# A graph convolution: row tiles for the first edge product, the self-connection moved into the loop's flushes, the first rows pipelined, base loads moved

**Profiler page.** The page is one execution under the profiler, slowest core; times in us unless marked ns, Lnnn a source line. Parts: engine busy times, 40 slices in busy tenths (PEclk is TensorE's granted clock), DMA queues, the critical chain, the costliest instruction groups (busy, mean ns, idle before and its releaser), DMA issues.

```text
span 528.2 us, 13114 instructions
## 1 busy us (share of the span) xinstructions
PE 509.2 (96%) x3791; PEld 451.0 (85%) x3791; DVE 373.0 (71%) x1165; ACT 261.0 (49%) x708; POOL 384.7 (73%) x409
## 2 busy tenths in 40 slices
PE   7798999999999999999999999999999999999997
PEld 6777888888888988889898898888888878888885
DVE  8956876777668677676686777767767577567666
ACT  8675526436355265364453652644635535436422
POOL 7674777777777777777777777777777777777771
PEclk8878999999999999999999999999999999999999
DMA  9841223231232232322312322223223123223221
GB/s 245 239 131 31 52 62 79 60 83 51 59 80 55 55 84 57 82 54 55 84 50 60 79 55 68 72 57 82 54 55 84 50 60 80 54 56 83 52 57 35
DMA packets 28447, 38.82 MB, mean 73 GB/s; under 512 B 7550, under 2 KB 19710, under 8 KB 28438
## 3 DMA queue, kind: packets, MB, share of 16 engines
q0 software_dynamic: 12896, 26.44, 19.6%
q1 hardware_dynamic: 15541, 12.27, 8.0%
HBM read 35.21 MB, written 3.47 MB: 73 GB/s over the span
## 4 chain that ended last, share of the span: by engine, by line
PE 68%; POOL 14%; issue 6%; DVE 5%; DMA 3%; DVEq 1%; POOLq 0%; ACT 0%; SPq 0%; ACTq 0%
POOL y_src L373 14%; PE w_ps L881 13%; PE fc_ps L876 13%; PE agg_ps L951 12%; PE agg_ps L947 11%; PE win_ps L925 10%; PE flush_ps L915 3%; PE agg_ps L964 2%; DMA out_sb<-x_dram 2%; DMA y_src<-y_table,idx_now 1%; PE agg_ps L962 1%; PE flush_ps L910 1%; DVE xn L549 1%; DVE prod L752 1%; PE w_ps L835 1%
## 5 line engine op out<-in xcount | busy, mean ns | idle before, releaser
L373 POOL DMA_INDIRECT y_src<-y_table,idx_now x387 | 366.3, 946 | 127.2 <-issue 110.6
L464 ACT ACTIVATE h_sb<-fc_ps 128x512 f32<-128x512 f32 x105 | 62.7, 597 | 210.4 <-PE fc_ps L876 210.4
L630 DVE SCALAR_TENSOR_TENSOR sel<-agg_ps,dst_rel,ea_sb 128x168 f32<-128x168 f32 x416 | 134.4, 386 | 7.4 <-DVE prod L776 3.9
L925 PEld LDWEIGHTS win_ps<-xn,hot 128*128 128x128 f32 x650 | 85.9, 194 | 37.7 <-issue 37.7
L881 PE MATMUL w_ps<-c_sb,h_sb 128*128 128x128 f32 x840 | 112.6, 277 | 2.0 <-DVE out_sb L655 2.0
L876 PE MATMUL fc_ps<-len_sb,fc_sb 128*128 (+1 forms) x212 | 109.2, 597 | 0.6 <-issue 0.6
L428 ACT ACTIVATE hot<-src_sb,c_sb 128x128 f32<-128x128 int32 x330 | 105.0, 390 | 9.0 <-PE win_ps L925 8.9
L881 PEld LDWEIGHTS w_ps<-c_sb,h_sb 128*128 128x128 f32 x840 | 102.3, 192 | 2.6 <-issue 2.6
L749 DVE TENSOR_TENSOR prod<-w_ps,y_src 128x256 f32<-128x256 f32 x91 | 38.6, 425 | 91.7 <-DMA y_src<-y_table,idx_now 46.3
L951 PE MATMUL agg_ps<-sel,prod 128*128 128x126 f32 x728 | 103.4, 285 | 0.0
L947 PEld LDWEIGHTS agg_ps<-sel,prod 128*128 128x128 f32 x728 | 89.5, 192 | 15.3 <-issue 13.1
(11 more groups left out here) (104 smaller groups left out, 328.5 us busy)
## 6 DMA issues: line engine op xcount, KB each, us to landing
y_src<-y_table,idx_now POOLq DMA_INDIRECT x387
len_sb<-lengths_dram SPq DMA_DIRECT2D x14, 256.0 KB
out_dram<-out_sb SPq DMA_DIRECT2D x13, 128.0 KB, 1.9
y_table<-xn SPq DMA_DIRECT2D x6, 256.0 KB, 3.7
src_sb<-src_rows_dram SPq DMA_DIRECT2D x14, 64.0 KB
out_sb<-x_dram SPq DMA_DIRECT2D x1, 832.0 KB, 8.2
ea_sb<-edge_at_dram SPq DMA_DIRECT2D x1, 832.0 KB, 4.8
out_sb<-x_dram SPq DMA_DIRECT2D x1, 512.0 KB, 5.3
```

The costliest lines, as they stand in the source:

```text
L373: pool.indirect_dma_start(y_src[:, slot, t, 0:FEAT], None, y_table[:, :], bass.IndirectOffsetOnAxis(idx_now[:, slot, t:t + 1], 0),).then_i ...
L464: nc.scalar.activation(h_sb[:, i, :], fc1_ps[i][:, :], ACT.Silu, scale=C_FC1).then_inc(silu_done, 1)
L630: last = nc.vector.scalar_tensor_tensor(sel[:, i, t, :, :], places.unsqueeze(1).to_broadcast([P, NK, WIN]), dst_rel[:, bass.ds(col + t, 1) ...
L925: last = nc.tensor.matmul(rows_ps, hot[:, g % 2, (c - lo) * P:(c - lo + 1) * P], y_sb[:, c, :], start=(c == 0), stop=(c == CHUNKS - 1))
```

**Old kernel.**

- three runs: 528.9 to 530.97 us, median 530.29 us
- profiled execution: 530.34 us, its span 528.2 us
- busy: PE, PEld: 509.2 us (96%), 451.0 us (85%)
- busy: DVE, ACT, POOL: 373.0 us (71%), 261.0 us (49%), 384.7 us (73%)
- `fc1` on PE (L876), two instructions each: 212 instructions, 109.2 us
- gathers on POOL (L373): 387 instructions, 366.3 us, mean 946 ns, idle before them 127.2 us

**Task.**

```python
h = jnp.maximum(_layernorm(x, axis=-1), 0.0)          # x: 3125 nodes x 128
x = x + gnn(h, node_vec1, src, dst, edge_attr_4, edge_attr_10, ...)

# gnn, for 53125 edges sorted by dst; _fctp is a linear map per irrep, times the node's attribute
s0, s1 = _fctp(x0, x1, node_attr, W_sc0, W_sc1)       # self-connection
y0, y1 = _fctp(x0, x1, node_attr, W_l10, W_l11)
hid = silu(edge_length_embedded @ W_fc1 / sqrt(10))   # 10 -> 100
w = hid @ W_fc2 / sqrt(100)                           # 100 -> 128: w1 w2 w3 w4
x0s, x1s = y0[edge_src], y1[edge_src]
mid0a = w1 * x0s * ea0
mid0b = w4 * einsum('eum,em->eu', x1s, ea1) / sqrt(3)
mid1a = (w2 * x0s)[:, :, None] * ea1[:, None, :]
mid1b = w3[:, :, None] * x1s * ea0[:, None, :]
agg = segment_sum(concat(mid0a, mid0b, mid1a, mid1b), edge_dst) / 4
z0, z1 = _fctp(m0, m1, node_attr, W_l20, W_l21)       # m0, m1: agg
out = sin(pi/8) * (s0, s1) + cos(pi/8) * (z0, z1)
```

**Modification.** The products of `fc1` took all 128 rows of the array, eight quads of 16 rows with weights that are zero outside one quad. They now take 32 rows, two quads one after the other in two row tiles, each quad with a bank of its own out of four, and are issued three quads ahead; the weights are made in the same bank. The lengths are loaded in halves of a turn. The self-connection, 25 products and 25 additions between the first stage and the loop, becomes one product and one addition in each flush, with a copy of the chunk's h. The transposes and maps of the first 16 gathered tiles overlap by one group, with four filling products between them, and VectorE in place of ScalarE scales these rows. The load of the next window's base is issued after a quad's products, the selection matrix behind the last quad of a turn is built between its tiles, and the flushes lie at quads 3 and 5 instead of 1 and 4.

```diff
-BASIS_ROWS = 16
+BASIS_ROWS = 32
+GROUP = 4
-FLUSH_AT = (1, 4)
+FLUSH_AT = (3, 5)
+SEL_PARTS = (range(0, 2), range(2, 3), range(3, TQ))
+FILL = 4
...
-        fc1_ps = [pb(f"fc1_ps{i}") for i in range(2)]
-        w_ps = [pb(f"w_ps{i}") for i in range(2)]
+        edge_ps = [pb(f"edge_ps{i}") for i in range(GROUP)]
...
@@ VectorE, first stage @@
                 if i == 0:
                     nc.vector.memset(out_sb[:, 0:LEAD, :], 0.0).then_inc(s_blank, 1)
+                    nc.vector.memset(h_all[:, 0:LEAD, :], 0.0).then_inc(s_blank, 1)
+                    nc.vector.memset(self_scale[:, 0:LEAD], 0.0).then_inc(s_blank, 1)
...
-            for g, (c, n) in enumerate(GROUPS):
-                dve.wait_ge(s_self, g + 1)
-                ps = self_ps[g % 3]
-                for k in range(n):
-                    last = nc.vector.scalar_tensor_tensor(
-                        x_sb[:, c + k, :], ps[:, k * P:(k + 1) * P], y_scale[:, c + k:c + k + 1],
-                        x_sb[:, c + k, :], ALU.mult, ALU.add)
-                last.then_inc(s_skip, 1)
...
+            def early_rows(g):
+                c, n = COL_GROUPS[g]
+                dve.wait_ge(s_y, g + 1)
+                nc.vector.tensor_tensor(
+                    columns(y_sb, c, n), y_ps[g % 4][:, 0:n * P].rearrange("p (c f) -> p c f", f=FEAT),
+                    y_scale[:, c:c + n].unsqueeze(2).to_broadcast([P, n, FEAT]), ALU.mult).then_inc(s_early, 1)
...
@@ VectorE, flushes: stage, to_output @@
+                nc.vector.tensor_copy(h_stage[:, half, :], h_all[:, bass.ds(c, 1), :].rearrange("p o f -> p (o f)"))
...
                 nc.vector.scalar_tensor_tensor(
+                    rows, ps[:, P:2 * P], self_scale[:, bass.ds(c, 1)], rows,
+                    ALU.mult, ALU.add).then_inc(skipped, 1)
+                dve.wait_ge(skipped, n)
+                nc.vector.scalar_tensor_tensor(
                     rows, ps[:, 0:P], attr_all[:, bass.ds(c, 1)], rows,
                     ALU.mult, ALU.add).then_inc(flushed, 1)
...
@@ VectorE, a quad @@
-                            base = nc.vector.value_load(base_row[0:1, bass.ds(quad, 1)],
-                                                        min_val=0, max_val=SLOTS_C * P - WIN)
...
+                            next_base = load_base(quad + 1)
                             add_sums(base, 1 - i, step)
+                            base = next_base
...
-                                if n == 1:
+                                if n == 0:
                                     add_sums(base, 1 - i, step)
+                                if n < TQ - 1:
+                                    build_sel((quad + 1) * TQ, 0, iota_ps[1 - i], SEL_PARTS[n])
...
@@ TensorE @@
-            def fc1(col, group, i):
-                nc.tensor.matmul(fc1_ps[i][:, :], fc1_sb[:, group, :], len_sb[:, col],
-                                 start=True, stop=True).then_inc(fc1_done, 1)
+            def fc1(half, pair):
+                for q in (2 * pair, 2 * pair + 1):
+                    rows = slice(q * BASIS_ROWS, (q + 1) * BASIS_ROWS)
+                    nc.tensor.matmul(edge_ps[q][:, :], fc1_sb[rows, :], len_sb[rows, half, :],
+                                     start=True, stop=True).then_inc(fc1_done, 1)
...
+            def fill():
+                for _ in range(FILL):
+                    nc.tensor.matmul(flush_ps[:, 0:P], ones[:, :], ones[:, :], start=True, stop=True)
+
+            fill()
+            transposes(len(GROUPS))
+            windows()
+            for g in range(len(GROUPS) + 1, ng):
+                fill()
                 transposes(g)
-                if g >= ng - 2:
-                    self_maps(g - (ng - 2))
-                maps(g)
+                fill()
+                maps(g - 1)
+            fill()
+            maps(ng - 1)
...
@@ TensorE, a flush: linear @@
+                nc.tensor.matmul(ps[:, P:2 * P], h_stage[:, half, :],
+                                 w_sb[:, W_SELF:W_SELF + P], start=True, stop=True)
...
@@ TensorE, a quad @@
-                        pe.wait_ge(silu_done, step + 2)
-                        fc2((j + 1) % 2)
-                        if j == BODY - 2:
-                            pe.wait_ge(s_len, (r * TURNS + b) * 16 + 32)
-                        fc1(bass.ds((b + (j + 2) // BODY) * QE, QE), (j + 2) % BODY, i)
                         if j < HOTS:
                             map_rows(j, r * TURNS + b)
+                        pe.wait_ge(silu_done, step + 2)
+                        fc2(j + 1)
...
                         last.then_inc(agg_done, 1)
+                        if j % 2 == 1:
+                            half = 1 - j // GROUP
+                            if j % GROUP == 1:
+                                pe.wait_ge(s_len[half], (r * TURNS + b) * 16 + 32 - 16 * half)
+                            fc1(half, j // 2 % 2)
```

More of the change, by code:

```diff
@@ L68 @@
 WARM_END = 1
+FILL = 4
 ROUND_UP = 0.51
-assert BODY * BASIS_ROWS == P
+assert GROUP * BASIS_ROWS == P and BODY == 2 * GROUP and BASIS <= BASIS_ROWS
 assert QUADS % BODY == 0 and SLOTS == BODY and EARLY < AHEAD < SLOTS
@@ L148, in edge_conv_program @@
         xn = sb("xn", [P, CHUNKS, FEAT])
-        h_t = sb("h_t", [P, CHUNKS, P])
+        h_all = sb("h_all", [P, SLOTS_C, P])
+        h_t = h_all[:, LEAD:, :]
+        self_scale = sb("self_scale", [P, SLOTS_C])
+        h_stage = sb("h_stage", [P, 2, P])
         y_sb = xn
@@ L153, in edge_conv_program @@
         ones = sb("ones", [P, P])
-        fc1_sb = sb("fc1_sb", [P, BODY, P])
-        len_sb = sb("len_sb", [P, (TURNS + 1) * QE])
+        fc1_sb = sb("fc1_sb", [P, P])
+        len_sb = sb("len_sb", [P, 2, QE])
         idx_sb = sb("idx_sb", [P, TILES + AHEAD * TQ], i32)
@@ L203, in edge_conv_program @@
         s_ea = sem("s_ea")
-        s_len_first = sem("s_len_first")
-        s_len = sem("s_len")
+        s_len = [sem(f"s_len{h}") for h in range(2)]
         s_src = sem("s_src")
@@ L298, in load_x, with load_lengths @@
                 sp.dma_start(x_sb[:, c:c + n, :], x_rows[:, c:c + n, :]).then_inc(s_x[i], 16)
-            def load_lengths(turn, done):
-                cols = bass.ds(turn * QE, QE)
-                sp.dma_start(len_sb[:, cols], lengths[:, cols]).then_inc(done, 16)
+            def load_lengths(half, turn):
+                cols = bass.ds((turn * 2 + half) * QE, QE)
+                sp.dma_start(len_sb[:, half, :], lengths[:, cols]).then_inc(s_len[half], 16)
             sp.sem_inc(s_out, 16)
-            sp.sem_inc(s_len, 16)
             sp.dma_start(idx_sb[:, :], src_idx).then_inc(s_idx, 16)
@@ L313, in _ @@
             sp.dma_start(dst_sb[:, :], dst_tiles).then_inc(s_dst, 16)
-            sp.dma_start(fc1_sb[:, :, :], fc1_w).then_inc(s_fc, 16)
-            load_lengths(0, s_len_first)
+            sp.dma_start(src_sb[:, :], src_rows[:, 0:P]).then_inc(s_src, 16)
+            sp.dma_start(fc1_sb[:, :], fc1_w).then_inc(s_fc, 16)
+            for half in range(2):
+                load_lengths(half, 0)
             sp.dma_start(ea_sb[:, TILES:, :], edge_at[:, TILES:, :]).then_inc(s_ea_first, 16)
-            sp.dma_start(src_sb[:, :], src_rows[:, 0:P]).then_inc(s_src, 16)
             for g, (c, n) in enumerate(GROUPS):
@@ L330, in _ @@
                     turn = r * TURNS + b
-                    sp.wait_ge(s_len, turn * 16 + 16)
-                    load_lengths(b + 1, s_len)
+                    for half in range(2):
+                        sp.wait_ge(fc1_done, turn * BODY + GROUP * (half + 1))
+                        load_lengths(half, b + 1)
                     sp.wait_ge(hot_apart, turn * HOTS + HOTS)
@@ L443, in _ @@
             relu(len(GROUPS) - 1)
[L444 to L447, removed]
+            ng = len(GROUPS)
+            centre(ng)
+            act.wait_ge(s_src, 16)
+            one_hot(0, 0)
+            for g in range(ng + 1, len(COL_GROUPS)):
                 centre(g)
@@ L450, in _, with silu @@
                     deviations(CHUNKS, EARLY * TQ, 2)
[L451 to L456, removed]
-                for k in range(n):
[L458 to L464, removed]
-                                     scale=C_FC1).then_inc(silu_done, 1)
[L467 to L473, removed]
+                relu(g - 1)
+            nc.scalar.preload_act_table(ACT.Silu)
+            relu(len(COL_GROUPS) - 1)
+            def silu(j):
+                nc.scalar.activation(h_sb[:, j % 2, :], edge_ps[j % GROUP][:, :], ACT.Silu,
+                                     scale=C_FC1).then_inc(silu_done, 1)
+            act.wait_ge(fc1_done, GROUP)
+            silu(0)
+            silu(1)
             def mapped_rows(turn):
@@ L485, in _ @@
                         step = r * QUADS + b * BODY + j
-                        act.wait_ge(fc1_done, step + 2)
-                        silu((j + 1) % 2)
                         act.wait_ge(y_free, step + BODY + AHEAD + 1 - EARLY)
```

(106 more changed lines are left out.)

35 lines of the change are left out of this document (13 added, 22 removed).

**Outcome.** The edit hardly moved the run time (-0.3%).

The changed kernel takes 527.24 us (median of 20 runs, 526.77 to 530.68), the kernel before 529.54 us (20 runs, 527.42 to 531.28): a ratio of 0.997, 95% interval 0.9958 to 0.9982. It is faster by 0.3% by the ratio and by 2.3 us or 0.4% by the medians, where 1.2% was predicted.

What follows compares the result with a forecast made beforehand. The prediction took GpSimd's gathers, one each 1.251 us, as the limit by the end, with TensorE beside them. Closing two pauses (1.39 + 4.78 = 6.2 us), with no change expected behind the last gather, gave 524 us, range 521.5 to 527.5.

Steps and rivals of the forecast that it cites:

- what paces the loop: GpSimd in the loop: 372 gathers without a pause from 52.09 to 516.26 us, each 1.251 us; time lost only before.
- the start: Ahead of the loop: first products near 39 instead of 49.55 us, both gather pauses gone, 6.2 us; last gather at 510.1.
- Behind it I expect no change: After the last gather: moving one-hot rows saves under 1 us, the last pair's self-connection costs about as much.
- the delay of the table: At the start: new memsets may delay the table by up to 0.4 us.
- the row tiles: fc1 in the loop: overlapped, about 0.43 us less per quad; hidden under 38.8 us of gathers per turn even if not.
- the slower side: In the loop: TensorE's clock falls to about 0.75, a turn takes 42.3 us, the kernel about 570; chance of slower 0.05.

**Why the prediction had the mechanism and missed the size.**

The main cause of the measured outcome: the time is set by GpSimd's 387 gathers, one each 1.251 us, before and after. The change lets VectorE's first products begin at 39.22 instead of 49.55 us, which removes two pauses of that stream, of 1.69 and 5.08 us where 0.30 is usual; and it gives back half of these 6.2 us, 0.88 where the stream begins and 2.22 behind its last gather. Row tiles have no part in it: with them alone undone the changed kernel took 527.92 us (ratio 0.9946 to the kernel before on its chip), with them 527.24 us (0.997). The kernel before with nothing changed but its self-connection left out lost the pauses in its profile, with the first products at 43.21 us, and took 526.05 us (0.9944).

- **Right: what paces the loop.** The prediction read from GpSimd's timeline that the gathers run without a break, and took only the pauses ahead of 52.09 us as a gain. The step stayed 1.251 us. The Trainium skill, "Perfetto Trace Analysis", section "What 'DMA-bound' means", says that solid DMA slices of an issuing engine show descriptor generation and are a limit of their own; the trace agrees, with 0.94 us of GpSimd and 0.30 us of gap per gather, while the DMA share is at 0.25 to 0.29.
- **Right in the numbers, incomplete in the cause: the start.** First products were estimated near 39 us and measured at 39.22, with a limit of about 43.4 us below which the pauses vanish; the last gather was forecast at 510.1 us and measured at 510.94. But no working was given for the 39 us, and the account of the pauses is incomplete in two points. The index copy of the first pause did not wait for a slot: it stands on ScalarE behind the second SiLU, which began at 42.09 us, when the `fc1` product behind 12 of the self-connection's products had come; the pause ended at 43.58 us, 6 us ahead of the first products. And part of the late start goes with TensorE's clock. In the profile of before it was granted at 0.50 from 24 to 32 us, after TensorE had been busy for 1.09 of the 4 us ahead of that; with the self-connection left out it was 1.00 there, after 1.91 of 4 us, and ScalarE took the third group of transposes 3.1 us earlier, ahead of any product that was left out. In the changed kernel, with its filling products, TensorE was busy for 3.40 of these 4 us and the clock stayed at 1.00. How the gain divides between the self-connection, the filling products and the pipelining stays open: no run has the new start with the self-connection in its old place.
- **Wrong: "Behind it I expect no change".** This is the step that failed. It set a saving of under 1 us, from building the last selection matrix between the products, against the self-connection of the last pair. Measured, the stretch from the last gather to the end grew from 11.94 to 14.16 us, which is the largest part of the 4.0 us that the gain fell short (6.3 us forecast from the median of three runs, 2.3 measured). The saving does not come: with the old order put back the stretch was 13.95 us, as the new order delays the last product by 0.49 us and saves 0.29 us behind it. The self-connection costs more than was allowed: with it also out of the flushes the stretch fell to 12.29 us, and from the last sums to the end from 7.27 to 6.15 us, 6.12 before. Moved from the start into the flushes, it stands twice in the tail that nothing hides: two copies, two products and two additions of 0.35 us with their waits. The 0.35 us that remain are likely the new memset of its scale and the wait behind it, which was not tried.
- **Too small: the delay of the table.** Up to 0.4 us was allowed for new memsets; the first gather started 0.88 us later. Memsets are not the reason, for VectorE ended the table at 21.27 us, 0.4 us earlier than before. The first gather started at 28.03 to 28.74 us in five profiles of the changed kernel and its variants, and at 27.15 us in both with the old start. Why the table lands later stays open; it was not tried.
- **Right by a margin that was wrong: the row tiles.** The prediction said that they hide under the gathers, with 31 to 32 us of TensorE per turn against 38.8 us, overlapped or not. They do overlap, 1.06 us a pair against 1.72, or 0.33 us per quad where 0.43 was estimated. The Trainium skill, "TensorEngine Tiling (Array Packing)", section "Key Properties", says that different tiles load weights and multiply in parallel; the trace agrees with these two numbers. But a turn took 35.2 us, and the right comparison is of the whole stream: 387 gathers are 12.5 turns' worth of 31, TensorE has 13 turns. In the changed kernel these take 37.0 us each on average, from the first product of weights at 36.27 us to the last pair of `fc1` at 516.72 us, so that is about what TensorE may take. With the row tiles undone it took 36.6 us and the kernel 527.92 us, still under the gathers. With each pair issued twice it took 37.8 us and the kernel 537.57 us.
- **Not seen: the slower side.** A granted clock near 0.75 would have cost some 45 us by the prediction. In the changed kernel the clock was 1.00 from 62 to 97.5 and from 477.5 to 513 us and 0.95 on average from 300 to 500 us, and the gathers kept their step.

Put together, 6.2 us gained, 0.88 and 2.22 us lost make the 3.1 us between the two spans. Between the medians it is 2.3 us, as the profiled execution of before lay 0.8 us above its median and that of the changed kernel 0.35 us below. So the 6.2 us of pauses, too, were read from one execution, and at the median they are probably less; no faster execution of the kernel before was traced.

**What to carry to other kernels.**

When one engine issues a fixed stream of equal steps, count all its steps and its pauses: only a pause, the start or what follows the last step can be gained, and work taken off another engine is worth nothing while the whole of it fits beside the stream. Compare total against total, with the different starts and counts, not one turn against one turn. Work moved from the head of a kernel into a loop also moves into the loop's last pass, where nothing covers it; price it there with its waits. And before a pause read from one profile is priced, look at the granted clock ahead of it: two executions here differed by 3.1 us ahead of anything that had been changed.

**What was not expected.**

TensorE's turn, where TensorE was the limit, hardly became shorter. Four pairs of row tiles saved 2.6 us and the two products of the self-connection added 0.44, yet the turn fell from 35.68 us (63.15 to 98.83) to 35.22 us (63.69 to 98.91). With the old order of VectorE's work put back it was 34.5 us (64.78 to 99.28), so that about 0.7 us of the loss was the new order; some 1.0 us stay unexplained. None of it touched the time.
